# Attention scores in 64-row tiles of TensorE, value products moved inside the quad, the down projection in three pieces

## What was changed

The four heads of a group become two pairs: head r of a pair stands on partitions 64r to 64r+47, with its three shift rows behind it at 64r+48, so a score product contracts over 48 or 51 rows of one half of the array. The causal mask is added by two products of 64 rows each in the same half instead of one of 128. The six stacked products of parts are laid out in device memory by nine stores a job, and read back by four loads a group; the zero rows and their fill are gone. In a quad the value products stand behind the first `ps_s` pair, ahead of the half-0 step, instead of at the end, and the second `ps_s` pair stands behind `ps_t` 2 and 3. The down projection is cut into one, one and two of its four tiles, at three places. The step tables are merged, with more steps at half 1. The copy of `ps_o` moves from quad 1 to quad 0 of a group.

```diff
-SH = 96
-KROWS = SH + PARTS
+SIDE = 64
+KROWS = PROD + PARTS
+PAIRS = J // 2
+HEADS = [PAIRS * (j % 2) + j // 2 for j in range(J)]
...
-FRONT_B_IN_A = {(6, 0): "norm_B", (6, 1): "qk_even_B", (7, 0): "qk_odd_B", (12, 1): "v_B"}
-SHIFTS = {(1, 0): "shift0", (5, 0): "shift1", (9, 0): "shift2", (13, 0): "shift3"}
-TAIL_IN_A = {(5, 1): "out_proj", (7, 1): "norm_mid", (8, 0): "gate0", (9, 1): "up0", (10, 1): "gate1",
-             (11, 1): "up1", (13, 1): "gate2", (14, 1): "up2", (15, 1): "down"}
+FRONT_B = {(6, 0): "norm_B", (6, 1): "qk_even_B", (7, 0): "qk_odd_B", (8, 0): "v_B"}
+SHIFTS = {(1, 0): "shift0", (5, 0): "shift1", (10, 0): "shift2", (14, 0): "shift3"}
+TAIL = {(5, 1): "out_proj", (7, 1): "norm_mid", (8, 1): "gate0", (9, 1): "up0", (10, 1): "gate1",
+        (11, 1): "up1", (12, 1): "gate2", (13, 1): "up2", (14, 1): "part0", (15, 0): "part1", (15, 1): "down"}
+PIECES = {"part0": (0, 1), "part1": (1, 2), "down": (2, TT)}
...
 def store_parts(layer, b):
-                for side in range(2):
-                    sp.dma_start(parts_dram[layer][b, side].rearrange("s e p t -> p (s e) t"), ...)
+                for n, part in enumerate(Q_PARTS):
+                    sp.dma_start(q[:, 2 * n:2 * n + 2, :], qk_parts[kind][0:64, part, :, :]).then_inc(parts_stored[layer], 16)
+                for n, count in K_PARTS:
+                    src = qk_parts[kind][64:128, 0:count, :, :].rearrange("p s e t -> p (s e) t")
+                    sp.dma_start(k[:, 2 * n:2 * (n + count), :], src).then_inc(parts_stored[layer], 16)
...
 def scores(layer, g, i, pair, number_of_group, job):
-                for n in range(2):
-                    j = 2 * pair + n
-                    mm = nc.tensor.matmul(bank[:, n, 0:keys], qr[0:SH, g, j, 128 * qt:128 * qt + 128],
-                                          kr[0:SH, g, j, 0:keys], start=True, stop=layer == LA)
-                    if layer == LB:
-                        mm = nc.tensor.matmul(bank[:, n, keys - 128:keys], identb[:, :], masks_b[:, 0, :],
-                                              start=False, stop=True)
+                for r in range(2):
+                    part = slice(SIDE * r, SIDE * r + PROD)
+                    mm = nc.tensor.matmul(bank[:, r, 0:keys], qr[part, g, pair, 128 * qt:128 * qt + 128],
+                                          kr[part, g, pair, 0:keys], start=True, stop=layer == LA)
+                if layer == LB:
+                    for half, first in ((0, 0), (1, 64)):
+                        for r in range(2):
+                            part = slice(SIDE * r, SIDE * r + 64)
+                            mm = nc.tensor.matmul(bank[:, r, keys - 128 + first:keys], halves_b[part, EYE, half, :],
+                                                  halves_b[part, MASK_S, half, first:128],
+                                                  start=False, stop=half == 1)
...
 def scores_t(layer, g, kb, j, number):
-                mm = nc.tensor.matmul(bank[:, q0:T], kr[0:KROWS, g, j, 128 * kb:128 * kb + 128],
-                                      qr[0:KROWS, g, j, q0:T], start=True, stop=layer == LA)
+                pair, r = divmod(j, 2)
+                part = slice(SIDE * r, SIDE * r + KROWS)
+                mm = nc.tensor.matmul(bank[:, q0:T], kr[part, g, pair, 128 * kb:128 * kb + 128],
+                                      qr[part, g, pair, q0:T], start=True, stop=layer == LA)
                 if layer == LB:
-                    mm = nc.tensor.matmul(bank[:, q0:q0 + 128], identb[:, :], masks_b[:, 1, :],
-                                          start=False, stop=True)
+                    part = slice(SIDE * r, SIDE * r + 64)
+                    for half, last in ((0, 64), (1, 128)):
+                        mm = nc.tensor.matmul(bank[:, q0:q0 + last], halves_b[part, EYE, half, :],
+                                              halves_b[part, MASK_T, half, 0:last], start=False, stop=half == 1)
...
 def body(turn):   # TensorE
                     scores_t(turn.layer, g, kb, 0, J * quad)
                     scores_t(turn.layer, g, kb, 1, J * quad + 1)
                     if group:
                         scores(group[0], group[2], kb, 0, ahead, turn.job + (g >= 2))
-                    step(turn, u, 0)
-                    if group:
-                        scores(group[0], group[2], kb, 1, ahead, turn.job + (g >= 2))
-                    scores_t(turn.layer, g, kb, 2, J * quad + 2)
-                    scores_t(turn.layer, g, kb, 3, J * quad + 3)
-                    step(turn, u, 1)
                     if turn.job0 or u:
                         before = (u - 1) % QUADS
                         weigh_values(turn.layer if u else turn.tail_layer, before // TT, before % TT,
                                      quad - 1, G * turn.job + g - (kb == 0))
+                    step(turn, u, 0)
+                    scores_t(turn.layer, g, kb, 2, J * quad + 2)
+                    scores_t(turn.layer, g, kb, 3, J * quad + 3)
+                    if group:
+                        scores(group[0], group[2], kb, 1, ahead, turn.job + (g >= 2))
+                    step(turn, u, 1)
```

More of the change, by code:

```diff
@@ L42 @@
 HALF = DH // 2
-PROD = 6 * DH
-SH = 96
-KROWS = SH + PARTS
+PRODUCTS = 6
+Q_PARTS = (0, 0, 0, 1, 1, 2)
+K_PARTS = ((0, 3), (3, 2), (5, 1))
+PROD = PRODUCTS * DH
+SIDE = 64
+KROWS = PROD + PARTS
+PAIRS = J // 2
+HEADS = [PAIRS * (j % 2) + j // 2 for j in range(J)]
 BIG = -3.0e38
@@ L83, in __init__ @@
         if self.job0 == JOBS - 1:
-            del steps[(13, 0)]
+            del steps[(14, 0)]
         if self.front_a:
@@ L89, in __init__ @@
         elif self.tail:
-            steps.update(TAIL_IN_A if layer == LA else TAIL_IN_B)
+            steps.update(TAIL)
         if self.front_b:
-            steps.update(FRONT_B_IN_A if layer == LA else FRONT_B_IN_B)
+            steps.update(FRONT_B)
         self.steps = steps
-        self.order = {name: i for i, (_, name) in enumerate(sorted(steps.items()))}
+        whole = [name for _, name in sorted(steps.items()) if not name.startswith("part")]
+        self.order = {name: i for i, name in enumerate(whole)}
     def number(self, name):
@@ L129 @@
 PROLOGUE_STEPS = len(PROLOGUE)
-RECIP_QUAD = {LA: 2, LB: 3}
+RECIP_QUAD = 2
 HIGH_B_QUAD = 11
-REST_DMAS = 11
+REST_DMAS = 15
 CASTS = 5
@@ L166, in sem @@
             return ctx.enter_context(nc.semaphore(name))
-        parts_dram = [nc.dram_tensor(f"parts_{n}", (NB, 2, PARTS, 2, HALF * H, T), BF16).ap() for n in "ab"]
+        parts_dram = [nc.dram_tensor(f"parts_{n}", (NB, 2, PRODUCTS, 2, HALF, H, T), BF16).ap() for n in "ab"]
         recip_dram = nc.dram_tensor("recip", (H, T), F32).ap()
@@ L183, in hybrid_block_kernel @@
             "p (n c h) -> p n c h", n=2, h=2)
+        SLOTS = PAIRS * TT
         def max_part(n, part):
-            return shift_words[:, n, MAXES * part:MAXES * (part + 1)]
+            return shift_words[:, n, 0:PARTS * J * TT].rearrange("p (r s c) -> p s r c", r=2, s=PARTS)[:, part]
         def upper_half(n, part):
-            return shift_halves[:, n, MAXES * part:MAXES * (part + 1), 1]
+            return shift_halves[:, n, 0:PARTS * J * TT, 1].rearrange("p (r s c) -> p s r c", r=2, s=PARTS)[:, part]
         shift_rows = sb("shift_rows", [PARTS * J * TT, 128], BF16)
@@ L224, in hybrid_block_kernel @@
         identf = sb("identf", [128, 128])
-        masks_f = sb("masks_f", [128, 2, 128])
+        halves_f = sb("halves_f", [128, 3, 2, 128])
         identb = sb("identb", [128, 128], BF16)
-        masks_b = sb("masks_b", [128, 2, 128], BF16)
+        halves_b = sb("halves_b", [128, 3, 2, 128], BF16)
+        MASK_S, MASK_T, EYE = range(3)
         cosines = sb("cosines", [128, T])
@@ L316, in _ @@
                     (w_int[0][:, :], w_gate), (w_int[1][:, :], w_up), (w_int[2][:, :], w_down),
-                    (masks_f[:, 0, :], mask_s), (masks_f[:, 1, :], mask_t),
                     (cosines[:, :], rope_cos), (sines[:, :], rope_sin)]
+            for side in (0, SIDE):
+                for kind, src in ((MASK_S, mask_s), (MASK_T, mask_t), (EYE, ident)):
+                    rest.append((halves_f[side:side + 64, kind, :, :], src.rearrange("(f p) c -> p f c", f=2)))
             assert len(rest) == REST_DMAS
@@ L327, in store_parts @@
                 sp.wait_ge(low_done[kind], b + 1)
-                for side in range(2):
-                    sp.dma_start(parts_dram[layer][b, side].rearrange("s e p t -> p (s e) t"),
-                                 qk_parts[kind][64 * side:64 * side + 64, :, :, :]
-                                 .rearrange("p s e t -> p (s e) t")).then_inc(parts_stored[layer], 16)
+                q, k = (parts_dram[layer][b, side].rearrange("n e i h t -> (i h) (n e) t") for side in range(2))
+                for n, part in enumerate(Q_PARTS):
[3 more added lines that the diff above has]
+                    sp.dma_start(k[:, 2 * n:2 * (n + count), :], src).then_inc(parts_stored[layer], 16)
```

(66 more changed lines are left out.)

23 lines of the change are left out of this document (7 added, 16 removed).

## The program it belongs to

```python
x = x + attn_a(layernorm(x), w1, b1, w2, b2)   # 16 heads of 8, no scale, no mask
x = x + ffn(layernorm(x), w_gate, w_up, w_down)  # silu(x wg) * (x wu), 384 wide, then wd; int weights / 127
x = x + attn_b(layernorm(x), wq, wk, wv, wo)   # rope on q and k, scale 1/sqrt(8), causal mask
x = x + ffn(layernorm(x), w_gate, w_up, w_down)

def attn(q, k, v):                             # per head: (512, 8)
    w = softmax(q @ k.T [* scale, causal mask])
    return w @ v                               # heads joined, then the output projection
```

## Baseline

| | |
|---|---|
| time of the profiled execution | 982.84 us |
| its span | 981.1 us |
| PE busy (share) | 916.4 us (93%) |
| DVE busy | 670.9 us (68%) |
| ACT busy | 600.3 us (61%) |
| POOL busy | 281.6 us (29%) |
| PE share of the chain that ended last | 67% |
| score products `ps_t`, `ps_s` (busy) | 290.7 and 265.3 us |
| their masks in LB (busy) | 103.2 and 98.9 us |
| value products `ps_o` (busy) | 232.1 us |

### Profiler output for the unedited kernel

How to read it: one execution, slowest core, us unless ns; L and a number is a source line. 1 busy time by engine, 2 the same in 40 slices (tenths; PEclk the granted TensorE clock), 3 DMA queues, 4 the chain that set the end, 5 groups by cost and what they waited for, 6 DMA issues and landing times.

```text
span 981.1 us, 19733 instructions
## 1 busy us (share of the span) xinstructions
PE 916.4 (93%) x6208; PEld 413.3 (42%) x6208; DVE 670.9 (68%) x1025; ACT 600.3 (61%) x1290; POOL 281.6 (29%) x371
## 2 busy tenths in 40 slices
PE   2699999999999999999999999999999999999885
PEld 1223333333334343333333555555555555555443
DVE  7588877977778778777776556666665666666413
ACT  1147866776777767767667555666565656565640
POOL 3421230453624434424244152522020202020200
PEclk9569999999999999999999999999999999999998
DMA  3612121122312222131221312232121212121000
GB/s 102 171 28 71 50 68 35 41 67 59 78 42 60 59 64 72 33 79 26 68 46 31 74 45 61 52 81 55 47 55 44 56 45 55 42 58 43 25 23 21
DMA packets 44626, 54.80 MB, mean 56 GB/s; under 512 B 14368, under 2 KB 33312, under 8 KB 44576
## 3 DMA queue, kind: packets, MB, share of 16 engines
q1 hardware_dynamic: 44576, 54.16, 22.0%
HBM read 33.42 MB, written 15.20 MB: 50 GB/s over the span
## 4 chain that ended last, share of the span: by engine, by line
PE 67%; issue 9%; DMA 7%; DVE 6%; ACT 4%; POOL 3%; SPq 3%; ACTq 0%; POOLq 0%; DVEq 0%
PE ps_o L553 17%; PE ps_t L537 15%; PE ps_s L524 12%; PE ps_step L465 8%; PE ps_step L472 4%; DMA recip_cols<-recip 3%; PE ps_step L437 3%; DVE shift_words L823 3%; ACT probs L677 2%; PE ps_s L527 2%; DMA recip<-recips 2%; PE ps_t L540 2%; PE ps_step L432 2%; PE ps_step L443 1%; POOL attn_t L1006 1%
## 5 line engine op out<-in xcount | busy, mean ns | idle before, releaser
L677 ACT ACTIVATE probs<-ps_t 128x512 f32<-128x512 f32 (+3 forms) x1024 | 475.2, 515 | 286.4 <-PE ps_t L540 149.2
L823 DVE TENSOR_REDUCE shift_words<-ps_s 128x2 f32<-128x1024 f32 (+3 forms) x512 | 504.7, 1019 | 173.1 <-PE ps_s L527 92.4
L537 PE MATMUL ps_t<-qr,kr 99*128 99x512 bf16 (+3 forms) x1024 | 290.7, 345 | 5.0 <-ACT probs L677 2.3
L524 PE MATMUL ps_s<-kr,qr 96*128 96x512 bf16 (+3 forms) x1024 | 265.3, 348 | 11.2 <-DVE shift_words L823 6.3
L553 PE MATMUL ps_o<-probs,vaug 128*32 128x512 f32 (+3 forms) x2048 | 232.1, 526 | 0.5
L537 PEld LDWEIGHTS ps_t<-qr,kr 99*128 99x128 bf16 x1024 | 89.4, 97 | 258.5 <-ACT probs L677 113.7
L524 PEld LDWEIGHTS ps_s<-kr,qr 96*128 96x128 bf16 x1024 | 97.7, 98 | 105.1 <-DVE shift_words L823 23.0
L540 PE MATMUL ps_t<-masks_b,identb 128*128 128x128 bf16 x512 | 103.2, 220 | 0.0
L527 PE MATMUL ps_s<-masks_b,identb 128*128 128x128 bf16 x512 | 98.9, 219 | 0.0
L553 PEld LDWEIGHTS ps_o<-probs,vaug 128*32 128x32 f32 x2048 | 40.3, 108 | 109.0 <-ACT probs L677 56.0
L995 POOL TENSOR_TENSOR shift_words<-shift_words 128x16 f32<-128x16 f32 x64 | 13.8, 216 | 242.2 <-DVE shift_words L823 242.2
(11 more groups left out here) (108 smaller groups left out, 701.3 us busy)
## 6 DMA issues: line engine op xcount, KB each, us to landing
parts_a<-qk_parts_A SPq DMA_DIRECT2D x16, 384.0 KB, 4.4
parts_b<-qk_parts_B SPq DMA_DIRECT2D x16, 384.0 KB, 4.4
o_cols<-o_raw SPq DMA_DIRECT2D x256, 16.0 KB
recip_cols<-recip SPq DMA_DIRECT2D x16, 256.0 KB, 3.5
qr<-parts_a SPq DMA_DIRECT2D x32, 96.0 KB
kr<-parts_a SPq DMA_DIRECT2D x32, 96.0 KB
qr<-parts_b SPq DMA_DIRECT2D x32, 96.0 KB
kr<-parts_b SPq DMA_DIRECT2D x32, 96.0 KB
```

Of the source, the lines that this page charges most:

```text
L524: mm = nc.tensor.matmul(bank[:, n, 0:keys], qr[0:SH, g, j, 128 * qt:128 * qt + 128], kr[0:SH, g, j, 0:keys], start=True, stop=layer == LA)
L537: mm = nc.tensor.matmul(bank[:, q0:T], kr[0:KROWS, g, j, 128 * kb:128 * kb + 128], qr[0:KROWS, g, j, q0:T], start=True, stop=layer == LA)
L677: nc.scalar.activation(probs[:, kb % 2, j, q0:T], ps_t[j % 2][:, q0:T], ACT.Exp, scale=1.0 if layer == LA else float(DH) ** -0.5).then_inc ...
L823: nc.vector.tensor_reduce(max_part(g % 2, 0)[:, first:first + TT + 1:TT], ps_s[pair][:, :, 0:keys], AX.X, ALU.max, negate=True).then_inc(m ...
```

## On the chip

Run time went down by 0.8%.

The changed kernel takes 975.37 us (median of five runs, 972.8 to 976.05) against 982.3 us in the same session: a ratio of 0.992, 95% interval 0.9901 to 0.9939. It is 7 us where 46 were forecast, and 975 us lies outside the range of 890 to 972.

A forecast was written before the change was run, and what follows sets the result against it. The prediction took TensorE to bound the kernel in both layers, busy for 93% of the span. Its sum was 982.75 - 35 (LA) - 16 (LB) + 4 (stores) = 936 us, 8 in 10 between 890 and 972.

The forecast's parts named there:

- the LB term of the sum: In LB, masks keep much of the cost and only half-1 steps gain: 2 us a job, 16 us in all.
- the products in the two halves of the array run side by side: In a quad, products in the array's two halves overlap: up to 0.9 us of TensorE less, 14 us a job.
- most of this can't be kept in LA: In LA, ScalarE's four exponentials have only two banks: 3.1 us for a quad without a step, where it was 2.9.
- a step at half 1 that disappears behind the last two exponentials: In LA quads, a half-1 step is hidden by exponentials: about 0.6 us in each of 14 quads.
- The stores, which were given 4 us at the start: At the start, more stores give a few us back, counted as 4 us added in the sum.
- it could be slower because products would not overlap: Without overlap of the halves, extra mask products and shape changes cost about 0.15 us in 256 quads: 1,020 us; slower 0.09.
- The part that was forecast for LA: In the LA jobs, about 5 us less a job, 35 us in all.

## Looking back

### Why the prediction was wrong

The main cause: in LB (the layer with the causal mask) the change puts the transposes of the normalised rows too early in TensorE's order. The wait there and the half clock behind it cost about 20 us of the 975: with these steps and the feed-forward steps behind them one quad later, the kernel took 955.1 us. That is half of the 39 us by which the forecast of 936 us missed. The step that failed is the LB term of the sum, 16 us to be gained, where LB lost 27.

- **That the products in the two halves of the array run side by side: right.** The trace shows a pair of products of 512 columns in a record of 0.39 us, where the record of a pair was 0.60 us before. The Trainium skill says in "TensorEngine Tiling (Array Packing)", section "Key Properties", that different tiles can execute weight loads and products in parallel. The trace agrees, by that 0.39 us.
- **That most of this can't be kept in LA, since ScalarE has only two banks: right, and nearly of the size forecast.** A quad without a step was forecast at 3.1 us where it had been 2.9; the one shown took 3.10 us, another that follows a step 2.61. The gain was to come from a step at half 1 that disappears behind the last two exponentials, and it did: a quad with such a step went from 3.75 to 3.29 us. Six LA jobs fell by 25.7 us, 4.3 us a job where 5 were forecast; a job there went from 62.7 to 58.4 us. ScalarE now sits idle 0.94 us behind the value products in the quad shown, and TensorE waits for its exponentials (39.3 us in the whole kernel where it was 2.3). The Trainium skill says in "TensorEngine Tiling (Array Packing)", section "PSUM Bottleneck", that tiling speeds up TensorE but not the emptying of its banks. The trace agrees: TensorE's busy time fell from 916.4 to 855.1 us, and ScalarE's stayed at 601.6 where it was 600.3.
- **That LB gains 2 us a job because steps at half 1 disappear behind the exponentials: here the prediction failed.** The later LB jobs went from 49.7 to 52.5 us. The sum counted what TensorE does in a quad and left out a chain that does not pass through the quad. From the start of the output projection over the residual, the statistics and the normalising on VectorE and GpSimd to the transposes it is 7.4 us (770.07 to 777.49 us before, 751.57 to 759.01 us after). Before, TensorE had two and a half quads and their steps for it and arrived 0.28 us early. The merged table gives it two quads: the projection moves from the first half of quad 6 to the second of quad 5, the transposes from the second half of quad 8 to that of quad 7. It arrives about 2.4 us early in each of six jobs. Both places stood in the step tables of the two kernels, and the wait of 0.28 us in the trace before said that there was no room. The steps at half 1, on which the term was built, gave little by themselves: quads 10, 11 and 12 of an LB job, each with a two-matmul step there, took 3.16, 2.54 and 3.59 us before, and 3.02 (with one short step more), 2.54 and 3.42 after.
- **The second thing left out: the clock.** After that wait TensorE ran about 6 us at a granted clock of 0.5, its level of 1.2 GHz, though it was busy in all of it. With the wait filled by products that nobody reads the clock stayed at 1.00, and the time fell from 975.4 to 967.2 us. In four LB jobs the clock took at least 1.9 us a job and the wait with the place of the tail at most 1.8; without both a job takes 48.8 us, 0.9 less than before, where 2 less were forecast. So even without that wait the LB term was sized twice too large. The Trainium skill says in "TensorE: Matmul & The Clock Gate", Part 1, that the throttled state is the default and activity releases it. The trace agrees, with 0.5 behind the wait and 1.00 where products fill it.
- **That the place is enough, without the tiles,** is shown by the kernel before with this step alone moved a quad ahead in five jobs: 1006.7 us instead of 982.0, 4.9 us for each job, with a wait of 3.17 us and the clock at 0.5.
- **The stores, which were given 4 us at the start, cost elsewhere, if at all.** The first transposed score product of job 0 came at 50.87 us where it came at 56.41, so the start gained 5.5 us instead of losing 4; job 0 behind it gave back 2.8. The three jobs at the start of LB lost 10.3 us; a wait for the shift rows stands in each (1.3, 2.3 and 2.8 us), behind the queue's stores, in the third the wait for the normalised rows too, and the clock was 0.91 and 0.85 in two of them. Over the three jobs the clock fell from 1.00 to 0.92: of 167 us that is 13 us of TensorE's time at full clock, enough for the whole loss by itself, but what brings the clock down there was not isolated. With the later transposes, and the shift rows ahead in the queue in these jobs, the waits for them were replaced by others and the time stayed at 955.7 us (955.1 with the later transposes alone). That the stores cause this loss was only argued; what would win it back stays open.
- **That it could be slower because products would not overlap: not what happened.** The strongest risk was another one, in the step tables, and the forecast did not name it.

The part that was forecast for LA (the layer without a mask) did come: LA and the stretches around it gave about 34 us, where the sum had 35 less the 4 of the stores, and had counted seven LA jobs of eight. LB took 27 of them back (10.3 + 11.1 + 5.4): the last two are mostly the place of the transposes, the first stays open.

### What to carry to other kernels

When a change makes TensorE's part of a stretch shorter or moves a step ahead, follow each step in TensorE's order back through the engines that prepare it, and compare that chain's length with what is left between its two ends: here a wait of 0.28 us in the trace before said that there was no room, and half a quad less, with shorter quads, made it 2.36 us. Count a wait twice: by its length, and by what the granted clock takes from the products behind it, here 1.0 to 1.8 us a job for the first and 1.9 to 2.3 for the second. Where the wait can't be removed, work that keeps the clock may be worth its place: it gained 8 us here. Orders in a DMA queue belong to the schedule that they serve: with the shift rows put back ahead of the moves of o, as in the kernel before, the changed kernel took 45 us more.

### What the runs showed of the hardware that was not expected

A wait of 2.36 us, in a TensorE that had been busy for 40 of the 42 us ahead of it at a clock of 1.00, was followed by a granted clock of 0.5 (1.2 GHz), and TensorE worked on at 0.5 for about 6 us before the clock rose (job 12 of the changed kernel; 0.60 in the window from 764 to 766 us, 1.00 in the next). After the wait of 3.17 us in the kernel before with the early step it was below 1.00 from 787 to 793 us. Extra products of 2.42 us in the place of the wait kept the clock at 1.00 and made the whole kernel 8 us faster (975.4 to 967.2 us), though they compute nothing that is used.
